# Masked graph attention with a row normalisation: VectorE's epilogue work moved to other steps of the block

## The chip, the cores and the metric

The kernel runs on one core of a Trainium2 chip. The metric is the device time of one execution in microseconds (us); the median of several executions counts, and less is better.

## The reference

For 4096 nodes with 256 features, `x` and `masked_x`, and a boolean 4096 x 4096 matrix `adj`:

```
scores = (masked_x Wlq)(x Wlk)^T / 16, where adj is false: -1e9
g      = one global score per row, es = masked_x Wes          (two more logits)
m      = max(row maximum of scores, g, es)
denom  = sum exp(scores - m) + exp(g - m) + exp(es - m)
res    = (exp(scores - m) lV + exp(g - m) gV + exp(es - m) eV) / denom
out    = layernorm(x + max(res, masked_x))                    (no weights, eps 1e-5)
```

Everything is in 32-bit floats. The kernel keeps that accuracy by splitting operands into a high and a low part (`k_hi`, `k_lo` and so on) and forming three products for each.

## The kernel before, in words

A prologue of some 85 us (not touched) makes the keys, the values, the queries and, for each row, the self part (`eV` with `es`), and stores queries and self parts in device memory.

The attention phase takes 16 blocks of 256 query rows (two tiles of 128, `QT`). Within a block the 4096 keys pass in 8 groups of 512 (`GB = 8`); four groups are a chunk (`CG = 4`), so a block has two chunks, each with its own maximum. Every engine walks over the same steps t = 0 to 139, one group per step, and at step t each of its operations works on a group some steps back. The order on each engine is written out by hand in these loops, and engines meet by semaphores alone:

- **TensorE** (lines 664 to 676): the scores of group t (`scores`, line 626); at t mod 4 = 0 it then transposes the folded maximum (`turn_top`, 633, result `turned`), weighs one half of group t-6 (`weigh`, 658 to 660), spreads the chunk's maximum over the partitions (`spread_max`, 642) and weighs the other half. `weigh` adds into `o_ps`, and at the start of a chunk it waits until ScalarE has copied the last chunk out of it (`part_taken`).
- **VectorE** (lines 780 to 812): at t mod 4 = 0 `find_max` (710, `tops`), then the masking of group t into a ring of eight buffers (`mask_scores`, 685), the running maximum (`running_max`, 693 and 696) and at t mod 4 = 3 two folds (700, 703); then `shift_scores` (719), twice at t mod 4 = 0 and once in the two steps after; `low_parts` (725), which gives p_lo of group t-4 and waits for ScalarE's p_hi; and last, at given steps of a block, a piece of the epilogue.
- **ScalarE** (857 to 870): `take_part` (848) copies a finished chunk from `o_ps` into `part`, weighted; it waits for `part_added` of the chunk before. Then the exponential (821) and its high part p_hi (825), which waits until TensorE has weighed the group two before. Further the weights of the parts (833), the global part into `total` (840), the normalisation (854).
- **GpSimd** (896 to 903): `refill` sets a ring buffer to -1e9 once p_lo of its group is made (875); `inverse_std` (890, 892) makes 1/sqrt(variance + eps); `queries_low` (879) splits the next block's queries, at t mod 8 = 5.
- **SP** issues the loads and stores in a fixed order per block; the load of the next self part `e_in` (605) waits for `base_made`, and mask piece 3 (groups 6 and 7, line 578) stands behind it.

The epilogue of block e on VectorE, in `total`: `row_max` (730, 735); `base` (740) adds the self part; `add_part(2e)` and `add_part(2e + 1)` (749) add the two chunks; `merge` (753, 757) divides and takes the maximum with `masked_x`; `moments` (763, 766, 771) adds `x` and takes mean and variance; `norm_shift` (778) forms -mean/std from GpSimd's `rstd`, for ScalarE. `first_of(t, GB + n)` gives the block whose turn it is at t mod 8 = n mod 8.

Of the kernel before, what the change touches and what calls it, by code (L numbers as in the profile page):

```python
# [31 lines left out]
GB = KT // GK  # L32
# [486 lines left out]
def attention(nc, sb, pb, sem, x, mx, mask, out, q_dram, e_dram, k_hi, k_lo, v_hi, v_lo, g_val, ident, one, consts,  # L519
# [40 lines left out]
    def first_of(t, n):  # L560

        return (t - n) // GB if t >= n and (t - n) % GB == 0 and (t - n) // GB < NB else None
# [5 lines left out]
    with block:  # L568
# [109 lines left out]
        def _(dve):  # L678
            def mask_scores(g):
                b, j = divmod(g, GB)  # L680
                m = j // 2
                dve.wait_ge(scores_ready, g + 1)
                dve.wait_ge(slot_filled, g + 1)
                dve.wait_ge(mask_loaded[m % 2], 16 * (2 * b + m // 2 + 1))
                nc.vector.copy_predicated(ring[:, j], mask_in[:, m % 2, GW * (j % 2):GW * (j % 2 + 1)],  # L685
                                          s_ps[:, j % 2]).then_inc(masked, 1)

            def running_max(g):
                c, i = divmod(g, CG)
                j = g % GB  # L690
                dve.wait_ge(masked, g + 1)
                if i == 1:
                    nc.vector.tensor_tensor(top[:], ring[:, j - 1], ring[:, j], ALU.max).then_inc(top_steps, 1)  # L693
                else:
                    dve.wait_ge(top_steps, TOPS * c + i - 1)
                    nc.vector.tensor_tensor(top[:], top[:], ring[:, j], ALU.max).then_inc(top_steps, 1)  # L696

            def fold_max(c):
                dve.wait_ge(top_steps, TOPS * c + 3)
                nc.vector.tensor_tensor(top[:, 0:2 * QB], top[:, 0:2 * QB], top[:, 2 * QB:4 * QB],  # L700
                                        ALU.max).then_inc(top_steps, 1)
                dve.wait_ge(top_steps, TOPS * c + 4)
                nc.vector.tensor_tensor(top[:, 0:QB], top[:, 0:QB], top[:, QB:2 * QB], ALU.max).then_inc(top_steps, 1)

            def find_max(c):
                dve.wait_ge(top_turned, c + 1)
                if c == 0:
                    for done, count in last_stores:
                        dve.wait_ge(done, count)
                nc.vector.tensor_reduce(tops[:, c // 2 % 2, :, c % 2], turned[:, 0:QB].rearrange("p (t k) -> p t k", t=QT),  # L710
                                        AX, ALU.max).then_inc(max_found, 1)

            def shift_scores(g):
                c, i = divmod(g, CG)
                if i == 0:
                    dve.wait_ge(max_spread, c + 1)
                s = ring[:, g % GB].rearrange("p (k q) -> p k q", q=QB)
                m = spread[:, 0:QB].unsqueeze(1).broadcast_to([P, GK, QB])
                nc.vector.tensor_tensor(s, s, m, ALU.subtract).then_inc(shifted, 1)  # L719

            def low_parts(g):
                dve.wait_ge(hi_ready, g + 1)
                if g > 1:
                    dve.wait_ge(pv_done, g - 1)
                nc.vector.tensor_tensor(p_lo[:, g % 2], ring[:, g % GB], p_hi[:, g % 2], ALU.subtract).then_inc(lo_ready, 1)  # L725

            def row_max(e):
                at = tops[:, e % 2]
                dve.wait_ge(e_loaded, 16 * (e + 1))
                nc.vector.tensor_copy(at[:, :, 2:4], e_in[:, :, 0:ES]).then_inc(tops_full, 1)  # L730
                dve.wait_ge(tops_full, e + 1)
                dve.wait_ge(max_found, 2 * (e + 1))
                if e > 0:
                    dve.wait_ge(part_w_ready, QT * e)
                nc.vector.tensor_reduce(neg_max[:], at, AX, ALU.max, negate=True).then_inc(negmax_made, 1)

            def base(e):
                dve.wait_ge(g_part_made, QT * (e + 1))
                for t in range(QT):
                    nc.vector.scalar_tensor_tensor(total[:, t], e_in[:, t, ES:ES + OW], part_w[:, t, 2:3], total[:, t],  # L740
                                                   ALU.mult, ALU.add).then_inc(base_made, 1)

            def add_part(c):
                dve.wait_ge(part_taken, QT * (c + 1))
                if c % 2 == 0:
                    dve.wait_ge(base_made, QT * (c // 2 + 1))
                else:
                    dve.wait_ge(part_added, c)
                nc.vector.tensor_tensor(total[:], total[:], part[:], ALU.add).then_inc(part_added, 1)  # L749

            def merge(e):
                dve.wait_ge(part_added, 2 * (e + 1))
                nc.vector.reciprocal(rden[:], total[:, :, D]).then_inc(rden_made, 1)
                dve.wait_ge(rden_made, e + 1)
                dve.wait_ge(mx_loaded, 16 * (e + 1))
                for t in range(QT):
                    nc.vector.scalar_tensor_tensor(total[:, t, 0:D], total[:, t, 0:D], rden[:, t:t + 1], mx_in[:, t],
                                                   ALU.mult, ALU.max).then_inc(merged, 1)
# [21 lines left out]
            for t in range(STEPS + 6):  # L780
                i = t % CG
                if i == 0 and 0 < t <= NG:
                    find_max(t // CG - 1)
                if t < NG:
                    mask_scores(t)
                    if i > 0:
                        running_max(t)
                    if i == CG - 1:
                        fold_max(t // CG)
                if i == 0 and 0 < t <= NG:  # L790
                    shift_scores(t - 4)
                    shift_scores(t - 3)
                if i in (1, 2) and CG <= t < NG + CG:
                    shift_scores(t - 3)
                if LAG_EXP <= t < NG + LAG_EXP:
                    low_parts(t - LAG_EXP)
                if (e := first_of(t, GB)) is not None:
                    row_max(e)
                if (e := first_of(t, GB + 3)) is not None:
                    base(e)  # L800
                if (e := first_of(t, GB + 5)) is not None:
                    add_part(2 * e)
                if (e := first_of(t, GB + 6)) is not None:
                    add_part(2 * e + 1)
                    merge(e)
                if (e := first_of(t, GB + 7)) is not None:
                    moments(e)
                if (e := first_of(t, GB + 9)) is not None:
                    norm_shift(e)
# [62 lines left out]
        @block.gpsimd  # L872
        def _(pool):
            def fill(slot):
                nc.gpsimd.memset(ring[:, slot], MASKED).then_inc(slot_filled, 1)  # L875

            def queries_low(b):
                pool.wait_ge(q_hi_done, b + 1)
                nc.gpsimd.tensor_tensor(q_in[:, b % 2, 1], q_raw[:], q_in[:, b % 2, 0], ALU.subtract).then_inc(q_split, 1)

            def refill(g):
                if g + GB < NG:
                    pool.wait_ge(lo_ready, g + 1)
                    fill(g % GB)

            def inverse_std(e):
                pool.wait_ge(stat_steps, STAT * (e + 1))
                if e > 0:
                    pool.wait_ge(normed, QT * e)
                nc.gpsimd.tensor_scalar(var_eps[:], mean_var[:, :, 1], EPS, 1.0, ALU.add, ALU.mult).then_inc(rstd_steps, 1)  # L890
                pool.wait_ge(rstd_steps, 2 * e + 1)
                nc.gpsimd.tensor_tensor(rstd[:], var_eps[:], consts[:, 0:2], ALU.pow).then_inc(rstd_steps, 1)

            for slot in range(GB):
                fill(slot)
            for t in range(STEPS + 6):
                if LAG_EXP <= t < NG + LAG_EXP:
                    refill(t - LAG_EXP)
                if (e := first_of(t, GB + 8)) is not None:
                    inverse_std(e)  # L900
                if t % GB == 5 and t // GB + 1 < NB:
                    queries_low(t // GB + 1)
# [31 lines left out]
```

## Time and profile before

| | |
|---|---|
| median of 3 runs | 896.6 us (896.42 to 896.67) |
| the profiled execution | 898.7 us, its span 897.0 us |
| mean granted TensorE clock | 0.99 |
| busy share of the span | TensorE 94%, VectorE 85%, ScalarE 42%, GpSimd 20% |
| TensorE weight loads | 92% |
| DMA, 16 engines | 20% |

The span is the time from the first to the last instruction; the rest of an execution lies around it. A busy share is a mean over the whole span; what a change in one step is worth is read from the timeline of a block, where an instruction's start, its length and the idle time in front of it can be seen. An instruction's length can overlap the start of the next one on the same engine, so the cost of an instruction in a queue is the distance from start to start.

### The profile page before, as it was taken

What the parts mean: (1) busy time and instruction counts of PE and PEld (TensorE: products, weight loads), DVE (VectorE), ACT (ScalarE), POOL (GpSimd) and SP (SyncE); (2) the same over time, 40 slices, a digit from 0 to 9 for tenths busy, and PEclk for the clock granted to TensorE, in tenths of its full rate; (3) what the DMA queues carried; (4) which work ended last, traced back from release to release, by engine and by line L of the source; (5) the groups of instructions that cost most, each with busy time, mean ns of one, the idle gap of its engine ahead of it and who ended that gap; (6) DMA issues with size and microseconds to landing.
All of it is one profiled execution on the core that took longest, in us unless ns stands there. A gap on an engine that the chain in (4) does not pass through costs nothing. (4 is left out here: it accounts for less than half of the span.)

```text
span 897.0 us, 16466 instructions
## 1 busy us (share of the span) xinstructions
PE 840.7 (94%) x6790; PEld 825.8 (92%) x6790; DVE 760.4 (85%) x902; ACT 372.7 (42%) x508; POOL 178.1 (20%) x200
## 2 busy tenths in 40 slices
PE   7999999999999999999999999999999999999975
PEld 6898989899999999998999999999989999999975
DVE  5853798998989899899989898998989898989983
ACT  5543234244534434353435344343534353443443
POOL 5400221121121221211221221211112212212000
PEclk9999999999999999999999999999999999999988
DMA  8278111111011212121110112121211101110101
GB/s 286 83 251 268 48 49 48 48 47 61 25 48 36 72 36 72 36 60 48 55 52 25 48 44 65 37 71 36 60 48 55 53 25 48 48 60 24 59 13 36
DMA packets 40585, 57.92 MB, mean 65 GB/s; under 512 B 3520, under 2 KB 22080, under 8 KB 40512
## 3 DMA queue, kind: packets, MB, share of 16 engines
q1 hardware_dynamic: 40240, 56.64, 20.2%
q8 instruction: 52, 0.85, 0.4%
q10 hardware_dynamic: 272, 0.26, 0.1%
q14 instruction: 21, 0.17, 0.1%
HBM read 44.24 MB, written 12.65 MB: 63 GB/s over the span
## 5 line engine op out<-in xcount | busy, mean ns | idle before, releaser
L626 PE MATMUL s_ps<-q_in,k_hi 128*128 128x256 f32 x2048 | 373.4, 282 | 1.3 <-PEq L109 1.3
L658 PE MATMUL o_ps<-v_hi,p_hi 128*128 128x258 f32 x1024 | 297.6, 291 | 22.0 <-ACT part L848 21.3
L626 PEld LDWEIGHTS s_ps<-q_in,k_hi 128*128 128x128 f32 x2048 | 315.5, 188 | 1.4 <-issue 1.4
L660 PE MATMUL o_ps<-v_hi,p_lo 128*128 128x258 f32 x1024 | 290.5, 284 | 0.0
L659 PE MATMUL o_ps<-v_lo,p_hi 128*128 128x256 f32 x1024 | 289.6, 283 | 0.0
L626 PE MATMUL s_ps<-q_in,k_lo 128*128 128x256 f32 x1024 | 288.4, 282 | 0.0
L875 POOL MEMSET ring<- 128x1024 f32 x128 | 121.7, 954 | 651.2 <-DVE p_lo L725 596.0
L825 ACT ACTIVATE p_hi<-ring 128x1024 fp32r<-128x1024 f32 x128 | 135.8, 1061 | 232.4 <-PE o_ps L660 231.2
L821 ACT ACTIVATE ring<-ring 128x1024 f32<-128x1024 f32 x128 | 134.7, 1052 | 202.3 <-DVE ring L719 202.3
L658 PEld LDWEIGHTS o_ps<-v_hi,p_hi 128*128 128x128 f32 x1024 | 195.5, 191 | 25.0 <-issue 24.1
L725 DVE TENSOR_TENSOR p_lo<-ring,p_hi 128x1024 fp32r<-128x1024 f32 x128 | 156.6, 1224 | 69.9 <-ACT p_hi L825 68.7
L659 PEld LDWEIGHTS o_ps<-v_lo,p_hi 128*128 128x128 f32 x1024 | 195.7, 191 | 0.0
L660 PEld LDWEIGHTS o_ps<-v_hi,p_lo 128*128 128x128 f32 x1024 | 195.2, 191 | 0.0
L626 PEld LDWEIGHTS s_ps<-q_in,k_lo 128*128 128x128 f32 x1024 | 193.1, 189 | 0.0
L685 DVE COPY_PREDICATED ring<-mask_in,s_ps 128x1024 f32<-128x1024 uint8 x128 | 169.2, 1322 | 14.2 <-PE s_ps L626 14.2
L719 DVE TENSOR_TENSOR ring<-ring,spread 128x1024 f32<-128x1024 f32 x128 | 152.7, 1213 | 0.9 <-PE spread L642 0.9
L696 DVE TENSOR_TENSOR top<-top,ring 128x1024 f32<-128x1024 f32 x64 | 82.9, 1295 | 2.2
L848 ACT ACTIVATE part<-o_ps,part_w 128x257 f32<-128x257 f32 x64 | 26.9, 472 | 35.5 <-DVE total L749 29.7
L693 DVE TENSOR_TENSOR top<-ring 128x1024 f32<-128x1024 f32 x32 | 39.2, 1225 | 1.1
L407 DVE TENSOR_TENSOR e_out<-e_ps,bev 128x258 f32<-128x258 f32 x32 | 13.2, 424 | 16.8 <-PE e_ps L428 16.5
L326 POOL TENSOR_TENSOR k_lo<-stage,k_hi 128x512 fp32r<-128x512 f32 x14 | 22.5, 1644 | 8.5 <-ACT k_hi L254 8.5
L749 DVE TENSOR_TENSOR total<-total,part 128x514 f32<-128x514 f32 x32 | 22.0, 688 | 2.6 <-ACT part L848 2.5
(102 smaller groups left out, 579.7 us busy)
## 6 DMA issues: line engine op xcount, KB each, us to landing
mask_in<-in_mask SPq DMA_DIRECT2D x64, 256.0 KB, 2.8
self_values<-e_out SPq DMA_DIRECT2D x16, 260.0 KB, 2.8
e_in<-self_values SPq DMA_DIRECT2D x16, 260.0 KB, 2.7
stage<-in_xT SPq DMA_DIRECT2D x8, 512.0 KB, 6.9
stage<-in_mxT SPq DMA_DIRECT2D x8, 512.0 KB, 4.3
queries<-q_out SPq DMA_DIRECT2D x16, 256.0 KB, 3.5
q_raw<-queries SPq DMA_DIRECT2D x16, 256.0 KB, 3.1
mx_in<-in_mx SPq DMA_DIRECT2D x16, 256.0 KB, 3.6
```

The costliest lines, as they stand in the source:

```text
L626: last = nc.tensor.matmul(s_ps[:, j % 2, QB * k:QB * (k + 1)], a[:, c, at], q_in[:, b % 2, h, c], start=(n == 0), stop=(n == len(steps) - 1))
L658: nc.tensor.matmul(o[:, 0:VW], p_hi[:, p % 2, at], v_hi[:, tile], start=first, stop=False)
L659: nc.tensor.matmul(o[:, 0:D], p_hi[:, p % 2, at], v_lo[:, tile], start=False, stop=False)
L660: last = nc.tensor.matmul(o[:, 0:VW], p_lo[:, p % 2, at], v_hi[:, tile], start=False, stop=final)
L685: nc.vector.copy_predicated(ring[:, j], mask_in[:, m % 2, GW * (j % 2):GW * (j % 2 + 1)], s_ps[:, j % 2]).then_inc(masked, 1)
L693: nc.vector.tensor_tensor(top[:], ring[:, j - 1], ring[:, j], ALU.max).then_inc(top_steps, 1)
L696: nc.vector.tensor_tensor(top[:], top[:], ring[:, j], ALU.max).then_inc(top_steps, 1)
L719: nc.vector.tensor_tensor(s, s, m, ALU.subtract).then_inc(shifted, 1)
L725: nc.vector.tensor_tensor(p_lo[:, g % 2], ring[:, g % GB], p_hi[:, g % 2], ALU.subtract).then_inc(lo_ready, 1)
L821: nc.scalar.activation(ring[:, g % GB], ring[:, g % GB], ACT.Exp).then_inc(exp_done, 1)
L825: nc.scalar.activation(p_hi[:, g % 2], ring[:, g % GB], ACT.Copy).then_inc(hi_ready, 1)
L875: nc.gpsimd.memset(ring[:, slot], MASKED).then_inc(slot_filled, 1)
```

## The change

`base` and the first addition become one step, t mod 8 = 4 (`base` was at 3, the addition at 5). `moments` goes from t mod 8 = 7 to the next block's step 0, behind that step's shifts and p_lo. GpSimd's `inverse_std` goes from step 0 to step 1, the step at which VectorE runs `norm_shift`. No instruction is added or taken away.

```diff
@@ VectorE's loop
                 if (e := first_of(t, GB)) is not None:
                     row_max(e)
-                if (e := first_of(t, GB + 3)) is not None:
+                if (e := first_of(t, GB + 4)) is not None:
                     base(e)
-                if (e := first_of(t, GB + 5)) is not None:
                     add_part(2 * e)
                 if (e := first_of(t, GB + 6)) is not None:
                     add_part(2 * e + 1)
                     merge(e)
-                if (e := first_of(t, GB + 7)) is not None:
+                if (e := first_of(t, GB + 8)) is not None:
                     moments(e)
                 if (e := first_of(t, GB + 9)) is not None:
                     norm_shift(e)
@@ GpSimd's loop
                 if LAG_EXP <= t < NG + LAG_EXP:
                     refill(t - LAG_EXP)
-                if (e := first_of(t, GB + 8)) is not None:
+                if (e := first_of(t, GB + 9)) is not None:
                     inverse_std(e)
```

## Rows read from the trace of the kernel before

**Rows 1.** Stretches: length, busy (x instructions) by engine, granted clock, DMA share, GB/s.

```profile
425.14:474.35 49.21, 47.23 (x394) 46.85 (x393) 44.22 (x52) 20.77 (x28) 9.77 (x11) 1.00 0.16 49
...
173.58:862.63 689.05, 659.10 (x5471) 653.60 (x5469) 618.64 (x716) 290.24 (x377) 132.66 (x150) 1.00 0.16 48
...
124.30:128.00 3.70, 3.66 (x21) 3.66 (x22) 3.49 (x4) 0.00 (x0) 0.95 (x1) 0.66 0.33 105
```

**Rows 2.** Timeline of TensorE: start, length, instruction, idle time before it and its releaser.

```profile
457.96 0.36 PE L658 MATMUL o_ps<-v_hi,p_hi 128*128 128x258 f32 x1 [1.24 <-ACT part L848]
...
472.06 0.43 PE L642 MATMUL spread<-ident,tops 128*128 128x128 f32 x2 [0.74 <-DVE tops L710]
...
124.34 0.44 PE L633 MATMUL turned<-ident,top 128*128 128x128 f32 x2 [2.23 <-DVE top L703]
```

**Rows 3.** Table of waits, whole span: who waited for whom, us, times, longest.

```profile
ACT part L848 <- DVE total L749: 29.7, 15, 2.0
```

**Rows 4.** Timeline of VectorE (DVE) over one block, from its step 5 on.

```profile
456.17 0.69 DVE L749 TENSOR_TENSOR total<-total,part 128x514 f32<-128x514 f32 x1
456.77 1.30 DVE L685 COPY_PREDICATED ring<-mask_in,s_ps 128x1024 f32<-128x1024 uint8 x1
458.11 1.49 DVE L696 TENSOR_TENSOR top<-top,ring 128x1024 f32<-128x1024 f32 x1
...
462.26 1.23 DVE L725 TENSOR_TENSOR p_lo<-ring,p_hi 128x1024 fp32r<-128x1024 f32 x1 [1.53 <-ACT p_hi L825]
...
465.12 1.32 DVE L685 COPY_PREDICATED ring<-mask_in,s_ps 128x1024 f32<-128x1024 uint8 x1
...
469.94 0.68 DVE L763 TENSOR_TENSOR total<-total,y_rows 128x512 f32<-128x512 f32 x1
...
471.61 0.39 DVE L710 TENSOR_REDUCE tops<-turned 128x2 f32<-128x256 f32 x1
...
476.53 1.23 DVE L725 TENSOR_TENSOR p_lo<-ring,p_hi 128x1024 fp32r<-128x1024 f32 x1 [1.09 <-ACT p_hi L825]
...
477.98 1.33 DVE L685 COPY_PREDICATED ring<-mask_in,s_ps 128x1024 f32<-128x1024 uint8 x1
...
481.62 1.22 DVE L725 TENSOR_TENSOR p_lo<-ring,p_hi 128x1024 fp32r<-128x1024 f32 x1
482.76 0.15 DVE L778 SCALAR_TENSOR_TENSOR shift<-mean_var,rstd 128x2 f32<-128x2 f32 x1
482.83 1.33 DVE L685 COPY_PREDICATED ring<-mask_in,s_ps 128x1024 f32<-128x1024 uint8 x1
```

**Rows 5.** Timeline of GpSimd (POOL) in the same block.

```profile
457.23 1.29 POOL L879 TENSOR_TENSOR q_in<-q_raw,q_in 128x512 fp32r<-128x512 f32 x1
...
477.82 0.95 POOL L875 MEMSET ring<- 128x1024 f32 x1 [6.79 <-DVE p_lo L725]
478.86 0.19 POOL L890 TENSOR_SCALAR var_eps<-mean_var 128x2 f32<-128x2 f32 x1
```

**Rows 6.** Timeline of VectorE at the end of the run, the last block.

```profile
884.15 0.88 DVE L740 SCALAR_TENSOR_TENSOR total<-e_in,part_w,total 128x257 f32<-128x257 f32 x2
885.13 0.69 DVE L749 TENSOR_TENSOR total<-total,part 128x514 f32<-128x514 f32 x1
...
893.10 0.16 DVE L778 SCALAR_TENSOR_TENSOR shift<-mean_var,rstd 128x2 f32<-128x2 f32 x1 [1.15 <-issue]
```

**Rows 7.** Timeline of VectorE in the first block.

```profile
113.74 1.22 DVE L725 TENSOR_TENSOR p_lo<-ring,p_hi 128x1024 fp32r<-128x1024 f32 x1
...
116.25 2.07 DVE L696 TENSOR_TENSOR top<-top,ring 128x1024 f32<-128x1024 f32 x1
...
119.38 1.21 DVE L725 TENSOR_TENSOR p_lo<-ring,p_hi 128x1024 fp32r<-128x1024 f32 x1
```

**Rows 8.** Timeline of GpSimd in the first block.

```profile
115.94 1.30 POOL L879 TENSOR_TENSOR q_in<-q_raw,q_in 128x512 fp32r<-128x512 f32 x1
```

**Rows 9.** The mask tile's transfers, 62 of line 578 and two of the prologue.

```profile
DMA to landing us min/median/max: 2.5/2.8/4.5
```

## The prediction

> **Words.** A block is 256 query rows. It takes eight steps, t mod 8 = 0 to 7; "step 4" below means t mod 8 = 4. VectorE's four large instructions of a step are the masking (line 685), the running maximum (693, 696), the subtraction of the maximum (719) and the low part p_lo (725); at steps 0 and 4 a second subtraction stands in place of the running maximum.
>
> **What bounds it now.** I first cut the span into blocks. One block is 49.21 us, and 14 of them are 689.05, 49.22 each, without drift [rows 1]. TensorE is busy for 47.23 of them, so it has 1.98 us of idle time per block. The timeline shows all of it in two places [rows 2]: 1.24 us at step 6, where the weighting waits for ScalarE's copy of `part`, and 0.74 us at step 0, where the spreading of the maximum waits for VectorE's `tops`. The table of waits names the cause of the first: ScalarE waits 29.7 us, 15 times, for the addition at line 749 [rows 3]. The second comes from VectorE's order: in the timeline `moments` (469.94) stands ahead of `find_max` (471.61) [rows 4]. VectorE is nearly full too, 44.22 us busy per block [rows 1], and part of its idle time is a latency that it can't shorten: at steps 0 and 4 p_lo waits for ScalarE's exponential of what VectorE has just shifted. So the question is not only what TensorE gets back (up to 1.98 x 14 = 28 us), but what VectorE needs for a block in its new order.
>
> **The two stalls go.** The first addition now stands right behind `base` in step 4. It starts 1.14 + 0.98 = 2.12 us after p_lo of step 4 starts, instead of 1.14 + 4.78 = 5.92 us [rows 4, 6]: 3.8 us earlier, against a stall of 1.24. `find_max` loses the 1.67 us of `moments` in front of it, against a stall of 0.74. TensorE alone would then need 47.23 us. What is late next is VectorE.
>
> **VectorE's new block**, start to start along its queue, from rows where nothing held it [rows 4], except for the two terms that get paragraphs of their own:
> - Step 0: `find_max` to p_lo 4.92 (471.61 to 476.53), p_lo and `row_max` 1.45 (to 477.98), and now `moments` 1.67 (469.94 to 471.61). Together 8.04.
> - Step 1: 4.85 with `norm_shift` (477.98 to 482.83), and a new wait of 2.25. Together 7.10.
> - Step 2: the four instructions, 4.78 (477.98 to 482.76).
> - Step 3: with the two folds 4.82, as step 7 (465.12 to 469.94); `base` has left.
> - Step 4: 4.92, p_lo 1.14 (481.62 to 482.76), `base` and the addition behind it 0.98 (884.15 to 885.13, the only place where they stand together [rows 6]), and the addition to the next masking 0.60 (456.17 to 456.77). Together 7.64.
> - Steps 5 and 6: masking to p_lo of step 5 3.64 (477.98 to 481.62), p_lo to the next p_lo 5.64 (below), and p_lo, second addition and `merge` 2.86 (462.26 to 465.12). Together 12.14.
> - Step 7: 4.82.
>
> Sum 49.34 us, against 49.22 today. The moves themselves add little; `base`, both additions and `moments` cost VectorE what they cost before. Two things eat the gain.
>
> **The new wait at step 1.** `inverse_std` moves to the same step as `norm_shift`, and on GpSimd's queue it stands behind that step's `refill`, which waits for that step's p_lo; on VectorE's queue `norm_shift` comes right behind this p_lo. So VectorE waits for a memset and two small operations. From the start of p_lo: 1.29 to the memset (476.53 to 477.82), 1.04 to `var_eps` (477.82 to 478.86) [rows 4, 5]; from there to `norm_shift` 1.15 less some 0.08 that `var_eps` itself was late, as at the end of the run, where nothing covers it [rows 6]. That is 3.40, where 1.14 passes now: a stall of 2.25. Today GpSimd does this a step earlier, under VectorE's masking. Queued behind the waiting `norm_shift` is all of VectorE. The lower bound is 0, if the wait were met in time; I see no order in which it is. The upper is this 2.25 and a few hundredths.
>
> **The lock at step 6.** GpSimd's subtraction of q_in (1.29 us at 457.23 [rows 5]) ran beside the running maximum of step 6 for its last 0.41 us, and that maximum took 1.49 [rows 4]. With the first addition gone from between them, VectorE reaches this maximum 0.60 earlier and meets 1.0 us of the subtraction. The first block, which has no addition there either, shows just this: the subtraction runs from 115.94 to 117.24, the maximum starts at 116.25 and takes 2.07, and p_lo to p_lo is 5.64 where the same four instructions take 4.78 [rows 7, 8]. So 0.86 per block, 0.58 more than today, and today's share was hidden under a p_lo that waited 1.53 us (for ScalarE, held by TensorE) in any case. Bounds: 0 if the two don't meet, 0.99 if the maximum is held to the subtraction's end. I take 0.86, the row with the same spacing.
>
> The Trainium skill ("SBUF — State Buffer", section "SBUF: two separate sides") says that GpSimd and a VectorE operation with two SBUF inputs share a port pair as an exclusive lock, when GpSimd's operation reads SBUF, and that the loser is blocked fully. The 0.86 of 0.99 nearly agrees; by the rule the sum would be 0.13 higher per block, an estimate of 1.7 us over 13 blocks. It speaks against this change.
>
> **SP's queue.** The load of `e_in` waits for `base`, now a step later, and mask piece 3 stands behind it. The mask is wanted at step 6, which is 0.98 + 0.60 + 4.78 = 6.36 us after `base` starts, 5.48 after its 0.88 us are over [rows 4, 6]; a mask landed in 2.8 us, at worst 4.5 [rows 9]. About 1 us stays free, so nothing. `x`, the result's store and the other masks keep more. The moved step issues no DMA of its own.
>
> **Sum.** The wait occurs in 14 blocks (the last two have no refill), all within the 14 of [rows 1]. The lock occurs in 13 of these (the last query block needs no split), so the last takes 49.34 - 0.86 = 48.48. That gives 13 x 0.12 - 0.74 = +0.8 us, and I take +0.9 for rounding. The half block ahead keeps its length within the sum's error. The tail I cost at nothing: `moments` delays one p_lo there by 1.67 us, beside TensorE's weighting of earlier groups; without that cover it would cost 1.67. The profiled execution took 898.7 us (span 897.0), 2.1 over the median of 896.6, so it would become 899.6, and the median **897.5**, up 0.1%. A difference under about 0.2% (1.8 us) a measurement of this kernel can't tell from none.
>
> **Rivals.**
> 1. The lock costs what it costs today or less (the spacing on GpSimd's queue comes out otherwise). At today's 0.86 - 0.58 = 0.28 per block VectorE needs 48.76, so 13 x -0.46 - 0.74 = -6.7: 889.9 us; at 0, 14 x -0.74 = -10.4, so 886. Against it stands the first block. Chance 0.12.
> 2. The wait at step 1 is covered. Then VectorE needs 47.09, TensorE's 47.23 bounds, and 14 x 1.99 = 28 us go: 868.7. Only the stalls that vanish speak for it; the order of both queues speaks against. Chance 0.08.
> 3. Slower: TensorE's clock. With VectorE the bound, TensorE waits for the folded maximum at steps 0 and 4, (49.34 - 47.23) / 2 = 1.06 us each. After 2.23 us of such idle time the granted clock was 0.66 over 3.7 us, partly at the lower of its levels (1.2 GHz instead of 2.4): 3.7 x 0.34 = 1.26 us lost [rows 1, 2], and at that place the spread maximum, and with it VectorE, is late by as much. In every one of 14 blocks it would be 2 x 14 x 1.26 = 35 us (932); at one wait in four 9 us (906). It decides where an idle time is long enough to bring the clock down: 1.24 wasn't, in any block (1.00 over all 14), so 1.06 should not be. Chance 0.08.
> 4. Mask piece 3 comes late: over 5.48 us to land, each further us costs 14. Chance 0.02.
>
> The Trainium skill ("TensorE: Matmul & The Clock Gate", Part 1) has TensorE fall to 1.2 GHz when it has been idle; that is rival 3, and the 1.00 beside idle times of 1.24 us doesn't show it at that length.
>
> **Numbers.** The forecast has 0.70; within it 0.48 no difference, 0.17 slower and 0.05 faster, since 0.1 us of error per block is 1.4 us. Faster: 0.05 + 0.12 + 0.08 = 0.25. Slower: 0.17 + 0.08 + 0.02 = 0.27. Same: 0.48. The range takes the forecast with 0.2 per block to either side and the stretch down to rival 1: 889.5 to 901. The likeliest case alone is 895 to 900.5.
>
> **What would show it.** Right: 49.3 us per block; no wait of ScalarE for line 749 and of TensorE for `part`; an idle time of about 2.2 us before line 778, released by GpSimd, 14 times; a running maximum of 2.07 us once per block; TensorE waiting for line 703 before line 633, twice a block. Wrong: line 778 without idle time (rival 2), the maximum at 1.2 to 1.5 us (rival 1), a clock under 1.00 within blocks (rival 3), masking that waits for a DMA (rival 4).

## The result and the profile after

The changed kernel takes 901.1 us in the median of five runs (900.8 to 902.0), the kernel before beside it 896.7 (896.4 to 898.0). The ratio is 1.0048, with a 95% interval of 1.0033 to 1.0062: slower by half a per cent, where the forecast was 897.5, up 0.1%, and the range ended at 901. The profiled execution took 902.0 us with a span of 900.3, against 898.7 and 897.0.

Both stalls that the change removes are gone, and nothing came of it. First the stretch of one block, with the columns of [rows 1]:

```profile
421.21:470.68 49.47, 47.22 (x394) 46.80 (x393) 44.51 (x52) 21.23 (x27) 9.78 (x11) 1.00 0.15 46
```

A block is 49.47 us where it was 49.21. The table of waits says what took the place of [rows 3]:

```profile
PE turned L633 <- DVE top L703: 37.7, 31, 3.0
...
DVE shift L778 <- issue: 29.3, 14, 2.2
...
PE o_ps L658 <- ACT part L847: 2.6, 1, 2.6
...
DVE shift L778 <- POOL rstd L891: 2.2, 1, 2.2
...
PE spread L642 <- DVE tops L710: 0.5, 1, 0.5
```

ScalarE's 29.7 us behind the addition have vanished; only the last block still lets TensorE wait for `part`, and TensorE waits for `tops` once, for 0.5 us. New are the waits of VectorE in front of `norm_shift`, some 2.17 us in each of 14 blocks: the table puts 13 of them down to nobody ("issue", together with the 1.15 us at the end of the run, which were there before) and one to GpSimd's `rstd`. New too are most of the 37.7 us of TensorE at the transposition (5.4 before), waiting for VectorE's last fold. VectorE's timeline over one block, from `find_max` of step 0 to the next:

```profile
421.21 0.42 DVE L710 TENSOR_REDUCE tops<-turned 128x2 f32<-128x256 f32 x1
...
429.29 1.31 DVE L685 COPY_PREDICATED ring<-mask_in,s_ps 128x1024 f32<-128x1024 uint8 x1
...
432.90 1.22 DVE L725 TENSOR_TENSOR p_lo<-ring,p_hi 128x1024 fp32r<-128x1024 f32 x1
436.29 0.16 DVE L778 SCALAR_TENSOR_TENSOR shift<-mean_var,rstd 128x2 f32<-128x2 f32 x1 [2.17 <-issue]
436.42 1.33 DVE L685 COPY_PREDICATED ring<-mask_in,s_ps 128x1024 f32<-128x1024 uint8 x1
...
441.20 1.34 DVE L685 COPY_PREDICATED ring<-mask_in,s_ps 128x1024 f32<-128x1024 uint8 x1
...
446.04 0.42 DVE L710 TENSOR_REDUCE tops<-turned 128x2 f32<-128x256 f32 x1
...
453.74 1.32 DVE L685 COPY_PREDICATED ring<-mask_in,s_ps 128x1024 f32<-128x1024 uint8 x1
...
459.87 2.08 DVE L696 TENSOR_TENSOR top<-top,ring 128x1024 f32<-128x1024 f32 x1
...
465.85 1.33 DVE L685 COPY_PREDICATED ring<-mask_in,s_ps 128x1024 f32<-128x1024 uint8 x1
...
470.68 0.42 DVE L710 TENSOR_REDUCE tops<-turned 128x2 f32<-128x256 f32 x1
```

The reader sees the two costs at a glance: 2.17 us of nothing before 436.29, and a running maximum of 2.08 us at 459.87. GpSimd's timeline of the same block names both culprits:

```profile
434.18 0.95 POOL L874 MEMSET ring<- 128x1024 f32 x1 [5.75 <-DVE p_lo L725]
435.22 0.19 POOL L889 TENSOR_SCALAR var_eps<-mean_var 128x2 f32<-128x2 f32 x1
435.49 0.70 POOL L891 TENSOR_TENSOR rstd<-var_eps,consts 128x2 f32<-128x2 f32 x1
...
459.56 1.29 POOL L878 TENSOR_TENSOR q_in<-q_raw,q_in 128x512 fp32r<-128x512 f32 x1
```

The refill starts when p_lo of step 1 is done, `rstd` ends 436.19, and `norm_shift` starts 0.10 later. The subtraction at 459.56 covers the first 0.98 us of the maximum.

**Where the 3.3 us of span lie.** I divide both spans at p_lo of steps 15 and 127, whose starts stand in VectorE's timelines. Before:

```profile
173.50 1.22 DVE L725 TENSOR_TENSOR p_lo<-ring,p_hi 128x1024 fp32r<-128x1024 f32 x1
...
862.55 1.22 DVE L725 TENSOR_TENSOR p_lo<-ring,p_hi 128x1024 fp32r<-128x1024 f32 x1
```

and after:

```profile
172.72 1.22 DVE L725 TENSOR_TENSOR p_lo<-ring,p_hi 128x1024 fp32r<-128x1024 f32 x1
...
864.76 1.22 DVE L725 TENSOR_TENSOR p_lo<-ring,p_hi 128x1024 fp32r<-128x1024 f32 x1
```

The 14 blocks between take 692.04 instead of 689.05 (+3.0). What lies ahead is 0.8 shorter, what follows 1.1 longer (900.3 - 864.76 = 35.54 against 34.45).

### The profile page after: what moved, and what is told of

Same layout as the page of the kernel before. It is cut to its first block and busy times, and to the rows that moved or that the text cites. A ratio compares the mean times of both kernels' runs of the same rounds, so it can differ in the third digit from the quotient of the medians.

```text
span 900.3 us, 16466 instructions
## 1 busy us (share of the span) xinstructions
PE 842.7 (94%) x6790; PEld 827.6 (92%) x6790; DVE 764.1 (85%) x902; ACT 379.1 (42%) x508; POOL 178.2 (20%) x200
## 5 line engine op out<-in xcount | busy, mean ns | idle before, releaser
L696 DVE TENSOR_TENSOR top<-top,ring 128x1024 f32<-128x1024 f32 x64 | 91.1, 1424 | 2.2
L633 PE MATMUL turned<-ident,top 128*128 128x128 f32 x64 | 14.2, 304 | 37.7 <-DVE top L703 37.7
L633 PEld LDWEIGHTS turned<-ident,top 128*128 128x128 f32 x64 | 6.6, 142 | 44.1 <-DVE top L703 44.1
L778 DVE SCALAR_TENSOR_TENSOR shift<-mean_var,rstd 128x2 f32<-128x2 f32 x16 | 2.6, 160 | 31.5 <-issue 29.3
```

## The experiments

Theory A is that of the prediction: VectorE has become the bound, and what bounds it are the wait behind GpSimd's refill (2.2 us) and the shared lock (0.86 us) on its queue. Rival B: the wait only replaces other waits, and the moved work itself costs. Rival C: TensorE's clock, or its new waits, set the time. Every ratio is to the kernel before, run on the same chip. To compare two kernels I use the length of a block, from one `find_max` to the next but one, since the starts and ends of executions differ by a microsecond or two.

**GpSimd's `inverse_std` ahead of the refill**, in the changed kernel:

```diff
             for t in range(STEPS + 6):
+                if (e := first_of(t, GB + 9)) is not None:
+                    inverse_std(e)
                 if LAG_EXP <= t < NG + LAG_EXP:
                     refill(t - LAG_EXP)
-                if (e := first_of(t, GB + 9)) is not None:
-                    inverse_std(e)
```

> The changed kernel with one thing undone: GpSimd does inverse_std of step 1 ahead of that step's refill, so it needs moments alone. Theory A (VectorE is the bound, and the wait in front of line 778 is 2.2 us of its queue): the idle time at line 778 goes, VectorE needs 49.46 - 2.2 = 47.3 us a block, about TensorE's own need, so 47.3 to 47.6 us a block and 870 to 875 us. Rival B (the wait only takes the place of time that VectorE would have waited elsewhere; the moved work itself costs): within 3 us of the changed kernel, 898 to 902. Rival C (TensorE's clock or its two waits for the folded maximum set the time): the waits at line 633 stay near 1.2 us each and the time stays.

Measured: 874.9 us, ratio 0.9728 (0.9703 to 0.9753). VectorE's timeline over one block:

```profile
745.75 0.42 DVE L710 TENSOR_REDUCE tops<-turned 128x2 f32<-128x256 f32 x1
...
758.57 0.15 DVE L778 SCALAR_TENSOR_TENSOR shift<-mean_var,rstd 128x2 f32<-128x2 f32 x1
...
782.55 2.06 DVE L696 TENSOR_TENSOR top<-top,ring 128x1024 f32<-128x1024 f32 x1
...
793.35 0.42 DVE L710 TENSOR_REDUCE tops<-turned 128x2 f32<-128x256 f32 x1
```

No idle time at line 778, the long maximum unchanged, a block of 47.60 us: 1.87 less. Swapping two calls on an engine that is 20% busy gives 26 us over 14 blocks. B falls, and C with it: TensorE's wait at the transposition shrinks by itself, from 37.7 us in 31 to 14.5 in 17 in the table of waits.

**The split of the queries one step earlier**, in the changed kernel:

```diff
-                if t % GB == 5 and t // GB + 1 < NB:
+                if t % GB == 4 and t // GB + 1 < NB:
                     queries_low(t // GB + 1)
```

> The changed kernel with GpSimd's split of the next queries (queries_low) one step earlier, at step 4, where VectorE's next instructions are the addition and a masking out of PSUM; the wait at line 778 stays. Theory A: the running maximum of step 6 falls from 2.07 us to 1.2, a block from 49.46 to 48.6, 13 blocks x 0.86 = 11 us less, 889 to 892 us. If the two operations merely meet elsewhere, the maximum is normal but the addition at line 749 or the subtraction at 879 is longer by up to 0.9 us, and the time stays at 898 to 902. Rival B expects no difference over 2 us.

Measured: 888.7 us, ratio 0.9897 (0.9870 to 0.9923). One block, VectorE's timeline:

```profile
781.94 0.42 DVE L710 TENSOR_REDUCE tops<-turned 128x2 f32<-128x256 f32 x1
...
789.03 0.69 DVE L749 TENSOR_TENSOR total<-total,part 128x514 f32<-128x514 f32 x1
...
795.78 1.22 DVE L696 TENSOR_TENSOR top<-top,ring 128x1024 f32<-128x1024 f32 x1
...
830.54 0.42 DVE L710 TENSOR_REDUCE tops<-turned 128x2 f32<-128x256 f32 x1
```

and GpSimd's in the same block:

```profile
789.11 1.77 POOL L878 TENSOR_TENSOR q_in<-q_raw,q_in 128x512 fp32r<-128x512 f32 x1
```

The maximum is back at 1.22 us and a block is 48.60, 0.87 less, as the lock's price says. The two operations do meet elsewhere: the subtraction starts 0.08 us after the addition and takes 1.77 instead of 1.29. But now GpSimd is the one held, and nobody waits for it.

**Both edits together**, the two diffs above in the changed kernel.

> The changed kernel with both edits: inverse_std ahead of the refill and queries_low at step 4. Theory A: VectorE needs 49.46 - 2.2 - 0.86 = 46.4 us a block, less than TensorE, which then bounds at about 46.9 (its 49.21 less the 1.40 and 0.91 us by which its two stalls lengthened the distance of its matmuls): 863 to 868 us, with TensorE's waits for the folded maximum near 0. Rivals B and C: 890 us or more.

Measured: 863.6 us, ratio 0.9619 (0.9589 to 0.9649), 3.8% under the kernel before and (0.9619 / 1.0048) 4.3% under the changed one, so the best of all. The stretch of one block:

```profile
734.76:781.52 46.76, 46.76 (x394) 46.76 (x393) 43.66 (x52) 21.00 (x27) 10.25 (x11) 1.00 0.15 48
```

TensorE is busy for all of the 46.76 us; its waits for the fold are 5.8 us in 3, none in a block of this stage. This is what the two moves are worth once both costs are taken away. The split at step 4 wasn't run without the moves, so how much of the 3.8% the moves carry alone isn't shown.

**`base` and the first addition moved alone**, in the kernel before:

```diff
-                if (e := first_of(t, GB + 3)) is not None:
+                if (e := first_of(t, GB + 4)) is not None:
                     base(e)
-                if (e := first_of(t, GB + 5)) is not None:
                     add_part(2 * e)
```

> The kernel before with one part of the change alone: base and the first addition at step 4; moments stays at step 7 and inverse_std at step 0. Theory A: TensorE's wait for part goes, there is no wait at line 778, but find_max stays behind moments, so TensorE's wait at the spreading at step 0 grows to 1.4 to 1.6 us, and the running maximum of step 6 takes 2.07 us; summed along both queues 49.0 to 49.2 us a block, 893 to 896 us. If the removed stall alone counted: 14 x 1.4 = 20 us less, 877. Rival B: 898 or more.

Measured: 894.1 us, ratio 0.9957 (0.9942 to 0.9972). `find_max` to `find_max` and TensorE's wait at the spreading, from the two timelines:

```profile
764.55 0.39 DVE L710 TENSOR_REDUCE tops<-turned 128x2 f32<-128x256 f32 x1
...
801.14 2.08 DVE L696 TENSOR_TENSOR top<-top,ring 128x1024 f32<-128x1024 f32 x1
...
813.62 0.40 DVE L710 TENSOR_REDUCE tops<-turned 128x2 f32<-128x256 f32 x1
```

```profile
814.07 0.43 PE L642 MATMUL spread<-ident,tops 128*128 128x128 f32 x2 [1.25 <-DVE tops L710]
```

and from its table of waits:

```profile
PE turned L633 <- DVE top L703: 14.0, 17, 2.6
```

A block of 49.07 us, so the removed stall of 1.24 us brought 0.15. The wait behind `moments` has grown from 0.74 to 1.25 (less than the 1.4 to 1.6 expected), and the maximum meets the lock: TensorE now waits some 0.59 us a block for the fold behind it (14.0 us in 17, three of which were there before). The two, 0.51 and 0.59, are what became of the rest.

**The same with the split at step 4:**

```diff
-                if t % GB == 5 and t // GB + 1 < NB:
+                if t % GB == 4 and t // GB + 1 < NB:
                     queries_low(t // GB + 1)
```

> The kernel before with base and the first addition at step 4 and with queries_low at step 4 on GpSimd; moments and inverse_std stay where they were. Theory A: without the lock the second half of a block is bound by TensorE instead of by VectorE, so that of the 0.86 us some 0.8 come back: 48.2 to 48.4 us a block against 49.05 of the run that moves base and the addition alone; 881 to 885 us. TensorE's wait at the spreading stays at 1.2 us. If the lock cost nothing without the wait at line 778: 894.

Measured: 884.9 us, ratio 0.9855 (0.9836 to 0.9874). VectorE's timeline over one block:

```profile
729.60 0.43 DVE L710 TENSOR_REDUCE tops<-turned 128x2 f32<-128x256 f32 x1 [0.71 <-PE turned L633]
...
777.84 0.43 DVE L710 TENSOR_REDUCE tops<-turned 128x2 f32<-128x256 f32 x1 [0.71 <-PE turned L633]
```

A block is 48.24 us, 0.83 less, and the maximum of step 6 is at 1.22; the difference to the run before it is 0.0102 of 897, 9 us, for an edit on GpSimd alone. So the lock costs without the wait at line 778 as well.

**`moments` and `inverse_std` moved alone**, in the kernel before:

```diff
-                if (e := first_of(t, GB + 7)) is not None:
+                if (e := first_of(t, GB + 8)) is not None:
                     moments(e)
...
-                if (e := first_of(t, GB + 8)) is not None:
+                if (e := first_of(t, GB + 9)) is not None:
                     inverse_std(e)
```

> The kernel before with the other part of the change alone: moments at step 0 behind the shifts and inverse_std at step 1 behind the refill; base stays at step 3 and the first addition at step 5. Theory A: the wait of 2.2 us at line 778 comes in, 14 times, and TensorE's wait for part at step 6 stays and grows to 2 us or more, because VectorE comes later to the addition; TensorE's wait at the spreading goes. Along both queues some 49.8 us a block, against 49.22: 14 x 0.6 = 8 us more, 902 to 908 us. If only the removed wait at the spreading counted: 14 x 0.9 = 13 us less, 884.

Measured: 913.6 us, ratio 1.0182 (1.0164 to 1.0200). The sign is right, the size is not: a block is 50.34 us (401.38 to 451.72 between two `find_max`), not 49.8. Its waits:

```profile
ACT part L848 <- DVE total L749: 35.8, 15, 2.4
...
DVE shift L778 <- issue: 29.3, 14, 2.2
...
PE o_ps L658 <- ACT part L848: 27.5, 16, 2.6
...
PE turned L633 <- DVE top L703: 17.4, 17, 2.2
```

The wait at line 778 is the same 29.3 us, and the stall at `part` grew from 1.24 to 1.66 a block. What I left out were two waits of TensorE at step 4, behind a VectorE that is late by its wait at line 778: some 0.84 us at the transposition (17.4 us in 17, three of which were there before), and 0.39 at the spreading, where `base` now stands in front of a late `find_max`:

```profile
452.19 0.43 PE L642 MATMUL spread<-ident,tops 128*128 128x128 f32 x2 [0.39 <-DVE tops L710]
```

With the 0.74 us at step 0 gone, TensorE's waits come to 0.91 us more a block, most of the 1.12 by which it grew.

**The suspected wait made longer**, in the changed kernel (`spare` is a tile of 320 columns that nothing reads):

```diff
                 if (e := first_of(t, GB + 9)) is not None:
+                    for n in range(2):
+                        if 2 * e + n > 0:
+                            pool.wait_ge(spared, 2 * e + n)
+                        nc.gpsimd.memset(spare[:], 0.0).then_inc(spared, 1)
                     inverse_std(e)
```

> The changed kernel with the suspected wait made longer: two memsets of 320 columns of a spare tile, one behind the other, between step 1's refill and inverse_std on GpSimd. By the 0.95 us that 1024 columns take they are 0.3 us each and about 0.1 of handing over. Theory A: the idle time at line 778 goes from 2.17 to 2.9 to 3.0 us and each block is longer by just that, 14 x 0.75 = 10 to 11 us, 909 to 914 us. If the wait lay beside other waits of VectorE, under 3 us more.

Measured: 918.3 us, ratio 1.0216 (1.0181 to 1.0251), more than expected. The idle time and an undisturbed block are as foreseen:

```profile
228.68 0.42 DVE L712 TENSOR_REDUCE tops<-turned 128x2 f32<-128x256 f32 x1
244.47 0.16 DVE L780 SCALAR_TENSOR_TENSOR shift<-mean_var,rstd 128x2 f32<-128x2 f32 x1 [2.90 <-issue]
...
278.84 0.42 DVE L712 TENSOR_REDUCE tops<-turned 128x2 f32<-128x256 f32 x1
```

2.90 us and 50.16 a block: +0.73 of wait, +0.69 of block. So the wait passes into the time nearly one for one. That is 14 x 0.69 = 9.7 us; from p_lo of step 15 to that of step 127 the trace has 14.7 more than the changed kernel's (706.77 against 692.04). The rest comes in single blocks, and TensorE's timeline and the stretches say from where:

```profile
203.05 0.44 PE L635 MATMUL turned<-ident,top 128*128 128x128 f32 x2 [1.99 <-DVE top L705]
...
303.41 0.44 PE L635 MATMUL turned<-ident,top 128*128 128x128 f32 x2 [1.99 <-DVE top L705]
```

```profile
203.55:206.95 3.40, 3.40 (x31) 3.40 (x30) 3.40 (x5) 0.12 (x1) 0.95 (x1) 1.00 0.00 0
...
303.90:307.30 3.40, 3.40 (x18) 3.40 (x17) 2.64 (x4) 0.00 (x0) 0.95 (x1) 0.51 0.00 0
```

After an idle time of 1.99 us at 303.41 the granted clock was 0.51 for 3.4 us, the lower of its levels (1.2 GHz instead of 2.4); after one of the same length two blocks ahead it stayed at 1.00. In the 14 blocks it fell behind eight of these waits, of 1.95 to 2.30 us, and stayed behind six, of 1.87 to 1.99. This is rival 3 of the prediction, which the changed kernel itself doesn't meet: its idle times at that place are 1.02 and 1.23 us (1.59 once), and its blocks are at 1.00.

## Why the prediction was right in kind and short in size

The likeliest case was no measurable difference (up 0.1%); it became half a per cent slower, by the mechanism that was forecast. A plus of 0.12 us a block lay within the sum's own error, so that its sign came out is partly luck; that the two costs (2.25 and 0.86 us) eat the gain is not.

**The two stalls go** was right, and that TensorE's need would then not count. At 47.23 us that need was put too high: with both edits, where TensorE is busy all the time, a block is 46.76.

**VectorE's new block** came out at 49.47 us against a sum of 49.34. Step by step from the timeline above: step 0 8.08 (summed 8.04), step 1 7.13 (7.10), step 2 4.78, step 3 4.84 (4.82), step 4 7.70 (7.64), steps 5 and 6 12.11 (12.14), step 7 4.83. No term is off by more than 0.06, but nearly all are off to the same side: the terms were taken as differences between rows of other neighbours, and one distance in the new order is seen to be longer (0.13 from `norm_shift` to the masking after the wait, 0.07 before); for the others the reason isn't shown. That is the term that was mis-sized: 49.47 against 49.22 in 13 blocks and 48.59 in the one without the lock give +2.6 us where the sum said 0.8. The measured +3.0 has another 0.35, which the sum lacks: one block is 49.82 us long, since one of its maskings starts late, for a reason that the trace doesn't name.

```profile
783.04 1.33 DVE L685 COPY_PREDICATED ring<-mask_in,s_ps 128x1024 f32<-128x1024 uint8 x1 [0.32 <-issue]
```

The same 0.32 us stand once in each of the four kernels that have the wait at line 778, and in none of the others. From 897.5 to the median of 901.1 some 1.4 us more are missing; those executions have no rows, so where they lie stays open. The profiled one, forecast at 899.6, took 902.0, and for that the blocks (2.2) and the two ends (-0.8 and +1.1) account.

**The new wait** was right: from p_lo to `norm_shift` 3.40 us by the sum and 3.39 in the trace (432.90 to 436.29), where 1.14 passed before; the trace counts 2.17 of it as idle, from the end of p_lo. Removing it gave 1.87 us a block, as then TensorE's own need shows through (below, rival 2), and lengthening it by 0.73 cost 0.69. **The lock** was 0.86 by the sum; the maximum took 2.08 us, and freeing it gave 0.87. The first block of the kernel before had been the right row to take: the same spacing gave the same stretch. By the rule in the Trainium skill ("SBUF — State Buffer", "SBUF: two separate sides") the maximum would be held for the 0.98 us that the subtraction still ran; measured is somewhat less, 2.08 - 1.22 = 0.86, as in the row of before.

**SP's queue**: no masking waited for a transfer; `e_in` was issued at 453.05 and mask piece 3 at 453.44, some 5 us before step 6.

**The tail at nothing** was right as far as the rows tell, though this execution has 1.1 us more there. Ahead of the last transposition TensorE idled 2.15 us before the change and idles 3.00 after it:

```profile
862.69 0.68 PE L633 MATMUL turned<-ident,top 128*128 128x128 f32 x2 [2.15 <-DVE top L703]
```

```profile
864.89 0.69 PE L633 MATMUL turned<-ident,top 128*128 128x128 f32 x2 [3.00 <-DVE top L703]
```

and the granted clock behind it was low for longer than before the change, where 862.60 to 866.10 was at 0.52 and the 7.2 us after that at 0.97:

```profile
864.90:871.50 6.60, 6.60 (x33) 6.60 (x34) 3.76 (x4) 1.36 (x2) 0.00 (x0) 0.54 0.00 0
```

The run with the split at step 4 has the same order and the same idle time in the tail, and its clock didn't fall:

```profile
853.30 0.44 PE L633 MATMUL turned<-ident,top 128*128 128x128 f32 x2 [3.00 <-DVE top L703]
```

```profile
853.30:859.90 6.60, 6.39 (x52) 6.18 (x52) 4.80 (x5) 3.15 (x4) 0.00 (x0) 1.00 0.00 0
```

From p_lo of step 127 to the end it took 32.94 us (886.1 - 853.16), against the 35.54 of the changed kernel. The run that moves `base` and the addition alone, with `moments` at its old place and the clock at 1.00 there too, took 32.89 (891.9 - 859.01). So the moved `moments` cost nothing, and the 1.1 us are the clock's, which had fallen in the execution before as well, for less time.

The start of the run is 0.8 us shorter for reasons outside the change: the prologue ended some 0.9 later in this execution, and the clock didn't fall at the first block's transposition (idle time 2.21) as it did before the change (2.23 [rows 2]). All nine traces have 2.19 to 2.23 us there: in five the clock fell, and from the `find_max` behind it to the next one it took 24.4 us; in four it didn't, and it took 22.8 to 22.9.

**The rivals.** The first (a cheaper lock) and the second (a covered wait) didn't come; the experiments made each of them true and landed near their prices. Without the lock (the split one step earlier) the ratio of 0.9897 makes 887.4 us of 896.6, against 886 for a lock at nothing. Without the wait (`inverse_std` ahead of the refill) 0.9728 makes 872.2, against 868.7. The second is less good because the price compares the engines over a whole block, and each half has its own bound: from step 0 to step 4 that run takes 22.84 us (745.75 to 768.59), as TensorE needs it (22.87, 734.76 to 757.63, in the run with both edits), and from there 24.76, as VectorE needs it with the lock (24.64, 446.04 to 470.68, in the changed kernel). The third didn't come within the changed kernel's blocks. It came in the run with the longer wait, but the length of the idle time, by which the prediction wanted to tell, doesn't decide alone: the clock fell after 1.95 us and stayed after 1.99.

## What to carry to other kernels

When work is moved in a hand-written order, list for each engine what its queue holds at the new place and add up the distances from start to start; an engine that shows 85% busy can be the bound once its fixed waits are counted. Ask of every helper that is moved along (here two tiny operations on an idle engine) what it now stands behind, and who waits right there. And where two engines share a port, a step that gets shorter can slide into the other's long operation: look for a place in the trace where the two already stood at the new distance.

## What the runs showed of the hardware that was not expected

Where GpSimd's subtraction and a large operation of VectorE met, the one that started second was held. When GpSimd's subtraction started 0.3 us ahead, VectorE's maximum took 2.08 instead of 1.22; when VectorE's addition started 0.08 us ahead, the subtraction took 1.77 instead of 1.29. GpSimd's memsets beside VectorE's two-input operations stayed at 0.95 us and held nobody: the addition at line 749 took 0.69 us beside one as without. Nor did GpSimd's small `rstd` hold anybody: in the kernel before it started 0.2 us ahead of a running maximum (479.13 and 479.35) and ran 0.70, and the maximum took 1.23 all the same.

Whether TensorE's clock falls after an idle time isn't settled by its length here. It fell after 1.95 us and not after 1.99 in one execution; after 2.21 in one execution and not in another; and after 3.00 in the changed kernel, but not in the run with the split at step 4. Up to 1.66 us (at `part`, in the run that moves `moments` alone, 1.00 over all its blocks) it didn't fall. As far as these rows tell, an idle time of about 2 us and more is thus a cost by chance, and a longer wait on another engine can cost more than its length. At the first block's transposition, where all nine traces have about the same idle time, it was worth 1.5 us.
